# A vision block on one core: filter parts made earlier, filter blocks in other slots

## What was changed

VectorE finds the largest tap one unit sooner and makes the filter parts (`kpair`) two units sooner, and the state weights three units later; TensorE's three small operations that serve them are put in the new order, so the state powers are transposed behind `kpair`. The groups' slots are permuted: groups 0 and 1 go to the third and fourth part of `toe`, group 2 to the second, group 3 to the first, and the clears follow. On the queue of SyncE the loads of the first four blocks go ahead of the loads of the second and third weight matrix; group 3 waits for the transposed powers.

```diff
-    CLEAR_AT = {6: 0, 8: 1, 10: 5}
+    CLEAR_AT = {6: 2, 8: 3, 10: 5}
...
-        slot32 = [toe[:, i * BLOCKS:(i + 1) * BLOCKS] for i in range(TS - 1)] + [gray_b[:, :]]
+        slot32 = [toe[:, i * BLOCKS:(i + 1) * BLOCKS] for i in (2, 3, 1, 0, 4)] + [gray_b[:, :]]
...
-            for i in range(3):
-                load_weights(i)
+            load_weights(0)
             sp.wait_ge(s_kpair, 1)
             sp.dma_start(filters.rearrange("p l c e -> p (l c e)"), kpair.rearrange("p l c e -> p (l c e)")).then_inc(s_kd, 16)
             sp.wait_ge(s_kd, 16)
+            for i in range(2):
+                load_toeplitz(i)
             sp.wait_ge(s_seamd, 16)
-            for i in range(TS):
+            load_toeplitz(2)
+            sp.wait_ge(s_powT, 1)
+            load_toeplitz(3)
+            for i in range(1, 3):
+                load_weights(i)
+            for i in range(4, TS):
                 load_toeplitz(i)
...
-            clear(2)
-            clear(3)
+            clear(0)
+            clear(1)
...
                     pool.wait_ge(s_glo, NU)
+                    pool.wait_ge(s_powT, 1)
                     clear(CLEAR_AT[i])
...
             def powers_transposed():
                 pe.wait_ge(s_pow, 1)
-                pe.wait_ge(s_kmax, 1)
+                pe.wait_ge(s_kpair, 1)
...
             def largest_tap():
-                pe.wait_ge(s_sw, 1)
+                pe.wait_ge(s_kmax, 1)
...
                 if k == 10:
+                    largest_tap()
+                if k == 11:
+                    largest_spread()
+                if k == 13:
                     powers_transposed()
-                if k == 11:
-                    largest_tap()
-                if k == 13:
-                    largest_spread()
...
                 if k == 11:
+                    filter_largest()
+                if k == 12:
+                    filter_parts()
+                if k == 14:
                     state_weights()
-                if k == 12:
-                    filter_largest()
                 for g, half in STATS_AT.get(k, ()):
                     token_stats(g, half)
-                if k == 14:
-                    filter_parts()
```

## The computation

```python
gray = jnp.einsum('bchw,c->bhw', x, w)[:, None]
edges = conv(gray, scharr, padding='SAME')
h = jnp.sqrt(jnp.square(edges)).sum(axis=1) / 2
# attention: a causal convolution over positions, one filter for each of the 256 channels
Lambda = -jnp.exp(LR) + 1j * jnp.exp(LI)
C = (CR + 1j * CI) * (jnp.exp(Lambda) - 1.0) / Lambda
K = jnp.einsum('hn,nl->lh', C, jnp.exp(Lambda[:, None] * pos[None, :])).real
xn = layernorm(layernorm(h)) * gamma + beta
h = h + irfft(rfft(xn, 2 * L) * rfft(K, 2 * L))[:, :L] + D * xn
# feed-forward: activations to 8 bits by token, weights to -1, 0, 1
z = layernorm(h)
h = h + bitlinear(silu(bitlinear(z, w_gate)) * bitlinear(z, w_up), w_down)
```

## The kernel as it stood

| | |
|---|---|
| time, median of 3 (lowest to highest) | 266.42 us (265.32 to 267.27) |
| the profiled execution: its time, its span | 267.99 us, 266.2 us |
| mean granted clock of TensorE | 0.974 of full speed |
| PE (matmul) busy | 228.4 us, 86% |
| VectorE (DVE) busy | 222.3 us, 83% |
| GpSimd (POOL) busy | 194.8 us, 73% |
| ScalarE (ACT) busy | 181.7 us, 68% |
| load of a filter block, issue to landing (median) | 9.7 and 10.6 us for its two halves |

### Its profile

One profiled execution on the slowest core, in us unless ns is written; L12 is line 12 of the kernel. 1 busy time (PEld: TensorE's weight loads), 2 busy tenths in 40 slices (PEclk: granted clock), 3 DMA queues, 4 the chain that ended last, 5 costly groups with the idle time before them and its releaser, 6 DMA issues. The chain is left out here.

```text
span 266.2 us, 5484 instructions
## 1 busy us (share of the span) xinstructions
PE 228.4 (86%) x1862; PEld 135.8 (51%) x1862; DVE 222.3 (83%) x379; ACT 181.7 (68%) x310; POOL 194.8 (73%) x302
## 2 busy tenths in 40 slices
PE   0499999999983899799999659598888999999975
PEld 0144544544431666487787423255555665566654
DVE  3888787997979929376589998999998899999993
ACT  5454446469999686349991349949785896877733
POOL 8547789589999799999940066867898566976682
PEclk9999999999998999799999967999999999999999
DMA  6899977480769999999999000333439755557564
GB/s 197 258 317 281 289 229 241 129 270 2 260 181 221 219 219 219 219 191 221 174 234 146 0 2 0 62 67 72 99 83 156 166 131 118 118 131 167 133 155 165
DMA packets 78122, 43.55 MB, mean 164 GB/s; under 512 B 42509, under 2 KB 77709, under 8 KB 78095
## 3 DMA queue, kind: packets, MB, share of 16 engines
q1 hardware_dynamic: 78088, 43.22, 71.5%
q10 hardware_dynamic: 10, 0.03, 0.0%
HBM read 29.31 MB, written 4.49 MB: 127 GB/s over the span
## 5 line engine op out<-in xcount | busy, mean ns | idle before, releaser
L1158 PE MATMUL psum<-mixed,bparts 128*128 128x512 f16 x288 | 66.1, 390 | 10.2 <-POOL mixed L685 10.2
L1158 PEld LDWEIGHTS psum<-mixed,bparts 128*128 128x128 f16 x288 | 28.4, 99 | 45.6 <-POOL mixed L685 10.2
L836 POOL TENSOR_SCALAR toe<-toe,ptm 128x1024 f16<-128x1024 f32 x31 | 34.8, 1123 | 8.5 <-DVE ptm L1791 4.1
L1775 DVE TENSOR_TENSOR toe<-psum,raw 128x1024 f32<-128x1024 f32 x30 | 36.7, 1222 | 3.7 <-ACT raw L1089 2.4
L1089 ACT ACTIVATE raw<-psum,gsc 128x1024 f32<-128x1024 f32 x32 | 35.8, 1117 | 1.8 <-PE psum L1321 1.7
L1779 DVE TENSOR_REDUCE ptm<-toe 128x1 f32<-128x1024 f32 x30 | 36.4, 1214 | 0.6
L1321 PE MATMUL psum<-wgT,mixed 128*128 128x512 bf16 x128 | 34.5, 394 | 2.8 <-ACT raw L1089 2.8
L1321 PE MATMUL psum<-wuT,mixed 128*128 128x512 bf16 x128 | 33.7, 387 | 0.0
L1344 PE MATMUL psum<-wdT,toe 128*128 128x256 f16 x256 | 33.1, 273 | 0.0
L1662 DVE SCALAR_TENSOR_TENSOR h<-psum,ksc,h 128x512 f32<-128x512 f32 (+2 forms) x17 | 18.5, 1091 | 16.7 <-PE psum L1270 11.9
L761 POOL TENSOR_TENSOR h<-h,bias 128x512 f32<-128x512 f32 x16 | 31.7, 2021 | 0.1
(11 more groups left out here) (216 smaller groups left out, 496.8 us busy)
## 6 DMA issues: line engine op xcount, KB each, us to landing
img<-in_x_dram SPq DMA_DIRECT2D x16, 768.0 KB, 6.8
toe<-filters SPq DMA_DIRECT2D x14, 512.0 KB, 9.7
out_dram<-h SPq DMA_DIRECT2D x32, 128.0 KB, 2.0
toe<-filters SPq DMA_DIRECT2D x14, 256.0 KB, 10.6
raw<-in_L_ffn_w_gate_dram SPq DMA_DIRECT2D x1, 1024.0 KB, 7.2
img<-in_L_ffn_w_up_dram SPq DMA_DIRECT2D x1, 1024.0 KB, 5.6
img<-in_L_ffn_w_down_dram SPq DMA_DIRECT2D x1, 1024.0 KB, 7.8
gray_b<-filters SPq DMA_DIRECT2D x2, 512.0 KB, 9.5
```

Of the source, the lines that this page charges most:

```text
L836: pool.tensor_scalar(pq[:, n % QR, :], prod[:, n % PR, :], ptm[:, 2, n % TR:n % TR + 1], HMAGIC, op0=ALU.mult, op1=ALU.add).then_inc(s_pq, 1)
L1158: last = T.matmul(dst, bparts[:, bp, 3 * o + dx, :], gparts[:, u % PS, gp, :, dx:dx + H], start=(dx + i == 0), stop=(dx + i == 4))
L1775: V.tensor_tensor(prod[:, n % PR].rearrange("p (j n) -> p j n", j=2), psum[:, 2 + 2 * (n % 2):4 + 2 * (n % 2), :], gate[:, n % 2].rearrang ...
```

## Expected

The prediction took the engines, not the block loads, to bound the time: 0 us gained from earlier loads and 0.4 us lost to the moved parts, 266.4 + 0.4 = 266.8 us, with 263.2 to 269.0 us in 8 of 10 cases.

## Measured

New time over old: 1.0181, so slower.

The changed kernel took 270.86 us (270.61 to 272.07), the kernel before 266.27 us beside it: a ratio of 1.0181, interval 1.0132 to 1.023. It is slower by some 4.6 us, outside the range that was forecast.

A forecast was written before the change was run, and what follows sets the result against it.

The forecast's parts named there:

- No matmul waits for a block, so earlier loads bring nothing: Convolution start: no TensorE wait names a filter block load, so loads some 6.5 us sooner count 0 us.
- The parts take 2.2 us wherever they stand: VectorE, edge stage: filter parts cost 2.2 us ahead of the third group's statistics, which end about 1.8 us later.
- GpSimd's chain slips by 1.3 us, and the start of the first groups with it: GpSimd behind the third group's statistics: 0.5 us to spare, slips 1.3 us; first two groups end up to 1.3 us later.
- The sum's term of 0.4 us: Whole kernel: net cost added to 266.4 us, giving 266.8 us.
- 0.6 us taken back: Behind the first two groups: a 0.6 us wait on VectorE's state products takes back part of their delay.
- Moving loads off the path costs nothing: SyncE's loads: blocks start some 6.5 us sooner, blocks 4 and 5 land up to some 2 us later; nothing waited for them.
- The faster way, in which the 2.5 us gap falls away and the time is about 263 us: TensorE's "issue" gap: an instruction fetch behind block loads, gone with some 1 us slow clock; faster by over 1% 0.18.
- The slower case, some 270 us by a late block 4 or 5: Convolution: a group meets a late block 4 or 5, time some 270 us; slower by over 1% 0.15.

## Review

### Why the prediction was wrong

**The measured outcome and its cause.** The change made the kernel slower, 270.86 for 266.27 us, since the convolution's first matmul starts 4.9 us later (88.85 for 83.95 us). That matmul waits for VectorE's scales of the last tokens, and these wait for two things that the early filter parts delay. First, ScalarE's seam copies: the parts now stand ahead of the last unit's gray and took 4.2 us instead of 2.2 us, so ScalarE idled 3.2 us for that gray, and all its later work, seam copies included, came at least 2.6 us later. Second, the block loads, now started at 70.62 us: the small transfer of seam rows into h, issued at 74.91 us behind them, let VectorE go on only at 81.25 us, after a wait of 4.8 us. The two lie side by side, not in a row. With the loads held until that transfer had landed, the start was at 86.78 us; with the transfer replaced by copies on ScalarE it was at 87.9 us; with the engines' order undone it was at 83.99 us.

So of the 4.9 us some 2.8 belong to the parts' delay alone and 2.1 come on top from the transfer. This split is rough, since single traces lie up to some 0.7 us apart: the edge sum just ahead of the parts starts at 63.71 us in the changed kernel and at 64.40 us before. Counted from that sum the start is 5.6 us late, 3.2 and 2.4 us by the same two kernels. That a late start is paid for was shown in the kernel before: with only the seam transfer issued later, at 79.18 us and behind block loads, the start came 9.5 us late and the time rose by 8.0 us.

**"No matmul waits for a block, so earlier loads bring nothing": right.** In the changed kernel too no wait of TensorE names a block load. With both delays in part taken away and the loads left early (filter cut short, seam rows by copies) the kernel took 268.16 us, not less than before. From the first state matmul to the end its trace has 178.0 us; that of the kernel before with the same copies has 177.4 us, so by these single traces nothing was gained behind the start either.

**"The parts take 2.2 us wherever they stand": wrong, and the first step that failed.** The duration was read where GpSimd ran small operations on 8 columns:

```profile
72.14 0.35 DVE L1516 TENSOR_SCALAR toe<-toe,ksc 128x256 f32<-128x256 f32 x1
72.53 0.46 DVE L1518 CAST kpair<-toe 128x256 f16<-128x256 f32 x1
...
71.24 1.80 POOL L552 TENSOR_TENSOR nr<-nr,half_power 128x8 f32<-128x8 f32 x1
```

At the new place GpSimd runs wide operations of 1.1 to 1.2 us one behind the other, and the parts' three wide operations grew from 0.35, 0.46 and 0.73 us to 0.89, 1.27 and 1.45 us. Both engines side by side in the changed kernel:

```profile
64.90 0.89 DVE L1523 TENSOR_SCALAR toe<-toe,ksc 128x256 f32<-128x256 f32 x1
65.82 1.27 DVE L1525 CAST kpair<-toe 128x256 f16<-128x256 f32 x1
67.12 1.45 DVE L1526 TENSOR_TENSOR kpair<-toe,kpair 128x256 f16<-128x256 f32 x1
...
64.47 1.16 POOL L697 TENSOR_TENSOR zlo<-z,zhi 128x512 f16<-128x512 f32 x1
...
65.59 1.18 POOL L691 TENSOR_TENSOR mixed<-gray_b,mixed 128x512 f16<-128x512 f32 x1
...
66.81 1.16 POOL L697 TENSOR_TENSOR zlo<-z,zhi 128x512 f16<-128x512 f32 x1
```

GpSimd's end at 65.63, 66.77 and 67.97 us; VectorE's scaling ends at 65.79, its cast at 67.09, its subtraction at 68.57 us, each behind one of them. With the three cut to a sixteenth of their columns they still took 0.81, 1.06 and 1.18 us, while the subtraction took 0.20 us in the one trace where GpSimd paused. The Trainium skill, "SBUF — State Buffer", section "Who interferes with whom", says that VectorE and GpSimd contend for one shared pair of ports: a VectorE operation with two SBUF inputs against a GpSimd operation that reads SBUF, and a cast or scaling when it runs in a mode that takes both of VectorE's port pairs; in that mode whoever issues first has the pair for its whole instruction, and the other fully blocks. Beside GpSimd's wide operations the trace agrees: the delay follows the length of GpSimd's operation, not that of VectorE's. Beside its power on 8 columns it does not: that ran from 71.24 to 73.04 us in the kernel before, and VectorE's cast inside it took 0.46 us, the same cast that took 1.27 us beside wide ones.

**"GpSimd's chain slips by 1.3 us, and the start of the first groups with it": the wrong chain.** GpSimd's chain did slip, by 2.6 us (70.95 to 73.53 us). But the start is set by the way from the last gray over ScalarE's seam copies to VectorE's last statistics and scales, which the prediction took as unmoved. The wait for those scales stood in its own rows (5.3 us), as the longest wait of TensorE there. The sum's term of 0.4 us is 4.9 us by the trace. The sum was loose by the prediction's own steps too, since a slip of 1.3 us with 0.6 us taken back would leave 0.7 us. Nor did it count that the parts' new place, ahead of the last gray, makes ScalarE idle even at their old length: 3.2 us less the growth of 2.1 us leaves an estimate of some 1.1 us.

**"Moving loads off the path costs nothing": wrong.** The sum looked at who waits for the loads, not at who shares the DMA engines with them. In the kernel before, the seam transfer was issued at 72.31 us, 3.5 us ahead of the first block load, and nothing waited for it. Behind loads it took 6.3 us in the changed kernel and 6.7 us in the kernel before with the late issue; without loads ahead of it, at most 1.5 us. The Trainium skill, "DMA: Bandwidth & Descriptors", section "Issuing engines are not separate DMA queues", says that transfers issued by different engines run on the same 16 DMA engines and interleave. The trace agrees that ScalarE's transfer has no way of its own past the loads of SyncE. The Trainium skill, "DMA: Bandwidth & Descriptors", section "Queues, rings and completion order", says that each DMA engine goes round the queues packet by packet. By that rule ScalarE's queue, with 10 packets in the whole execution, should soon have its turn; the measured 6.3 to 6.7 us do not bear that out here. They are the time from the issue until VectorE could go on, and where in between the transfer waits no run shows.

**The faster way, in which the 2.5 us gap falls away and the time is about 263 us: the gap was gone, but it did not decide.** The changed kernel's trace has no such gap. But neither has the trace of the kernel before with seam rows by copies, an execution of 263.78 us, nor that of the kernel before with its seam transfer issued 0.1 us behind the first load. So the gap can be missing without this change, and no run ties it to the early loads. That it was a fetch of instructions was only argued.

**The slower case, some 270 us by a late block 4 or 5: near the number by chance.** No wait of TensorE in the changed kernel names a block. Late blocks did cost time with the engines' order undone, where the waits for them came to 7.1 us and the time to 271.08 us.

### What to carry to other kernels

Before moving a transfer earlier, list what else is on the DMA engines in its new window, the smallest transfers first, and see who waits for each: 4 KB of seam rows cost more here than megabytes of blocks that nobody waited for. A duration belongs to its place: read what GpSimd does in the window that a VectorE operation is moved to. And follow every engine whose in-order work stands behind the moved piece up to the wait that is longest today.

### What the runs showed of the hardware

- A VectorE operation on 16 columns took 1.18 us beside a wide GpSimd operation and 0.20 us in a pause of it. Yet GpSimd's power on 8 columns (1.80 us from 71.24 us in the kernel before) did not hold VectorE's cast: it ran from 72.53 us in 0.46 us. GpSimd was itself slower there: the power took 1.66 us in the changed kernel, where no filter part ran beside it, and the two operations behind it 0.48 instead of 0.80 us. Small operands on GpSimd's side seem not to hold the ports for the whole instruction; no run tested that by itself.
- In the kernel before, a transfer of 4 KB on ScalarE's queue took 1.5 us when it was issued 0.1 us behind the first of a series of large loads of SyncE's queue, and 6.7 us when it was issued 3.6 us behind it.
- TensorE's longer idling cost little by its clock. In the 4 us from the first state matmul the granted clock was 0.50 of full speed in the changed kernel (its lower level, 1.2 GHz), behind 9.7 us of idling, and 0.57 before (mostly that level), behind 5.3 us; in the next 4 us it was 0.99 and 1.00. Some nine state matmuls after and eight before ran 0.43 us apart, against 0.22 us once the clock was back, and the twelfth started 4.36 and 4.05 us behind the first, a difference of 0.3 us.
